# Expert mixture: shared chunks first, routed chunks added to the output by accumulating scatters

## What was changed

All 24 shared chunks come before the routed ones. Their result with the residual is stored to the output, 13 sequences before the wait for the dispatch and 3 after it. Each routed chunk's four scatters write to the output itself and add to what is there (`compute_op=ALU.add`); the destination is the token's row, the same for both choices. GpSimd waits for all stores before the first of them, and before each later chunk's for those of the chunk before (`sent`). `sums`, the pair loads and the pair additions are gone.

```diff
-    EARLY = 21
-    chunks = ([("shared", j) for j in range(EARLY)] + [("routed", i) for i in range(ROUTED)] +
-              [("shared", j) for j in range(EARLY, CHUNKS)])
+    chunks = [("shared", j) for j in range(CHUNKS)] + [("routed", i) for i in range(ROUTED)]
...
+    STORED_FIRST = B - 3
...
+                def store(b):
+                    sp.wait_ge(returned, shared_at[((b + 1) * TILES - 1) // SUB] + 1)
+                    sp.dma_start(out[b, 0:(TILES - 1) * P, :].rearrange("(c p) d -> p c d", p=P),
+                                 g.h[:, b * TILES:(b + 1) * TILES - 1, :]).then_inc(stored, 16)
+                    sp.dma_start(out[b, (TILES - 1) * P:T, :], g.h[0:LAST, (b + 1) * TILES - 1, :]).then_inc(stored, 16)
+
                 for i in range(WEIGHTS):
                     fetch_weights(i)
+                for b in range(STORED_FIRST):
+                    store(b)
                 sp.wait_ge(scattered, 16 * TOP * N)
                 for i in range(AHEAD):
                     fetch_rows(i)
+                for b in range(STORED_FIRST, B):
+                    store(b)
...
-                sp.wait_ge(kept, routed_at[ROUTED - 1] + 1)
-                for b in range(WEIGHTS):
-                    fetch_pair(b)
-                for b in range(B):
-                    store(b)
-                    if b + WEIGHTS < B:
-                        fetch_pair(b + WEIGHTS)
...
             @block.gpsimd
...
+                summed = out.rearrange("b t d -> (b t) d")
+                pool.wait_ge(stored, 32 * B)
                 for i in range(ROUTED):
                     pool.wait_ge(returned, routed_at[i] + 1)
+                    if i:
+                        pool.wait_ge(sent[(i - 1) % ROWS_IN], 16 * SUB * ((i - 1) // ROWS_IN + 1))
                     for q in range(SUB):
-                        pool.indirect_dma_start(out=sums, out_offset=bass.IndirectOffsetOnAxis(
+                        pool.indirect_dma_start(out=summed, out_offset=bass.IndirectOffsetOnAxis(
                             ap=row_in[:, i % ROWS_IN, q, P:P + 1].bitcast(U32), axis=0),
                             in_=gated[:, i % 2, q, :], in_offset=None,
-                            bounds_check=TOP * N * P - 1, oob_is_err=False).then_inc(sent[i % ROWS_IN], 16)
-                for b in range(B):
-                    pool.wait_ge(pair_in[b % WEIGHTS], 32 * (b // WEIGHTS + 1))
-                    pool.wait_ge(returned, shared_at[((b + 1) * TILES - 1) // SUB] + 1)
-                    h = g.h[:, b * TILES:(b + 1) * TILES, :]
-                    pool.tensor_tensor(h, h, pair_of(b)[:, :, 0, :], ALU.add).then_inc(summed, 1)
+                            bounds_check=B * T - 1, oob_is_err=False, compute_op=ALU.add).then_inc(sent[i % ROWS_IN], 16)
...
-                def add_pair(b):
-                    dve.wait_ge(summed, b + 1)
-                    h = g.h[:, b * TILES:(b + 1) * TILES, :]
-                    dve.tensor_tensor(h, h, pair_of(b)[:, :, 1, :], ALU.add).then_inc(added, 1)
```

More of the change, by code:

```diff
@@ L2369, in dispatch @@
         place = sb("place", [P, N])
-        dest = sb("dest", [P, TOP, N], I32)
+        dest = sb("dest", [P, N], I32)
         in_tile, in_all = ps("in_tile", [P, 2, 512]), ps("in_all", [P, 2, 512])
@@ L2397, in _ @@
                 pool.iota(order_i[:, :], [[1, ROUTED]], base=0, channel_multiplier=0).then_inc(made, 1)
-                for k in range(TOP):
-                    last = pool.iota(dest[:, k, :], [[TOP * P, N]], base=k, channel_multiplier=TOP)
-                last.then_inc(made, 1)
+                pool.iota(dest[:, :], [[T, B], [P, TILES]], base=0, channel_multiplier=1).then_inc(made, 1)
                 pool.wait_ge(made, CONSTANTS)
@@ L2459, in _ @@
                     then(dve.tensor_copy(by_batch(places[:, k, :]), by_tile(place[:, :])))
-                dve.tensor_copy(rows[:, :, P].bitcast(I32), dest[:, 0, :])
+                dve.tensor_copy(rows[:, :, P].bitcast(I32), dest[:, :])
                 dve.tensor_copy(by_batch(rows[:, :, P + 1]), by_tile(top[0][:, :]))
-                dve.tensor_copy(second[:, 0, :].bitcast(I32), dest[:, 1, :])
-                then(dve.tensor_copy(by_batch(second[:, 1, :]), by_tile(top[1][:, :])))
+                then(dve.tensor_copy(by_batch(second[:, :]), by_tile(top[1][:, :])))
                 then(dve.tensor_tensor(passed[:, :, :], order[:, :].unsqueeze(2).broadcast_to([P, ROUTED, E_N]),
@@ L2483, in _, with experts @@
                 last.then_inc(counted, 1)
-def experts(nc, g, records, slots, sums, rows, places, second, table, w1_hi, w1_lo, w2_hi, w2_lo, b1, b2, out):
+def experts(nc, g, records, slots, rows, places, second, table, w1_hi, w1_lo, w2_hi, w2_lo, b1, b2, out):
     N = B * TILES
     CHUNKS = N // SUB
-    EARLY = 21
     LAG, RING, UPS, WEIGHTS, ROWS_IN, AHEAD = 3, 4, 4, 4, 6, 4
-    chunks = ([("shared", j) for j in range(EARLY)] + [("routed", i) for i in range(ROUTED)] +
-              [("shared", j) for j in range(EARLY, CHUNKS)])
+    chunks = [("shared", j) for j in range(CHUNKS)] + [("routed", i) for i in range(ROUTED)]
     sizes = [(SHARED if kind == "shared" else 1) * UNIT for kind, _ in chunks]
@@ L2509, in experts @@
     EVAC, BACK, TURN = 1, 4, 4
-    LATE = starts[shared_at[EARLY]] + 10
+    STORED_FIRST = B - 3
     def last_of(m):
@@ L2534, in experts @@
             sem(s) for s in ("turned", "rounded", "split", "up_done", "gelu_done", "hi_done", "lo_done", "hid_used"))
-        kept, turned_back, returned, scattered, renamed, summed, added = (
-            sem(s) for s in ("kept", "turned_back", "returned", "scattered", "renamed", "summed", "added"))
+        kept, turned_back, returned, scattered, renamed = (
+            sem(s) for s in ("kept", "turned_back", "returned", "scattered", "renamed"))
         weights_in = [sem(f"weights_in{k}") for k in range(WEIGHTS)]
@@ L2539, in experts @@
         sent = [sem(f"sent{k}") for k in range(ROWS_IN)]
-        pair_in = [sem(f"pair_in{k}") for k in range(WEIGHTS)]
         stored = sem("stored")
@@ L2561, in up_bias @@
             return weights[:, i % WEIGHTS, 4 * HID_E + k:4 * HID_E + k + 1].bitcast(F32)
-        def pair_of(b):
-            return weights[:, b % WEIGHTS, 0:TILES * TOP * P].bitcast(F32).rearrange("p (c k d) -> p c k d", c=TILES, k=TOP)
         def down_bias(m):
@@ L2634, in _ @@
                         pool.wait_ge(scattered, 16 * N * k)
-                        pool.tensor_copy(rows[:, :, P:P + 1], second[:, 0, :].unsqueeze(2)).then_inc(renamed, 1)
-                        pool.tensor_copy(rows[:, :, P + 1:P + 2], second[:, 1, :].unsqueeze(2)).then_inc(renamed, 1)
-                        pool.wait_ge(renamed, 2)
+                        pool.tensor_copy(rows[:, :, P + 1:P + 2], second[:, :].unsqueeze(2)).then_inc(renamed, 1)
+                        pool.wait_ge(renamed, 1)
                     for n in range(N):
@@ L2782, in _ @@
                     split_hid(f)
-                    if f >= LATE and (f - LATE) % 2 == 0:
-                        add_pair((f - LATE) // 2)
                     if f == starts[m] + sizes[m] - TURN - 1 and m + 1 < len(chunks):
@@ L2794, in _ @@
                 give_back(len(chunks) - 1)
-                for b in range((ENDS - LATE + 1) // 2, B):
-                    add_pair(b)
 def mixture(nc, g, e, records, slots, out):
@@ L2804, in sb @@
             return ctx.enter_context(nc.sbuf_tensor(name, shape, dt))
-        sums = nc.dram_tensor("e_sums", (TOP * N * P, P), F32, kind="Internal").ap()
         rows = sb("e_rows", [P, N, RECORD])
         places = sb("e_places", [P, TOP, N], U32)
-        second = sb("e_second", [P, TOP, N])
+        second = sb("e_second", [P, N])
         table = sb("e_table", [P, ROUTED], I32)
@@ L2815, in mixture @@
             dispatch(nc, g, logits, rows, places, second, table)
-        experts(nc, g, records, slots, sums, rows, places, second, table, e.w1_hi, e.w1_lo, e.w2_hi, e.w2_lo, e.b1,
+        experts(nc, g, records, slots, rows, places, second, table, e.w1_hi, e.w1_lo, e.w2_hi, e.w2_lo, e.b1,
                 e.b2[:, 0:1], out)
```

## The computation

```python
def _L1_ffn_ref(x, gate_w, gate_b, sw1, sb1, sw2, sb2, rw1, rb1, rw2, rb2):
    ...
    hs = gelu(einsum('td,nfd->ntf', t, sw1) + sb1)            # 2 shared experts, hidden 512 each
    shared = einsum('ntf,ndf->td', hs, sw2) + sb2.sum(axis=0)
    probs = softmax(t @ gate_w.T + gate_b)
    top_v, top_i = top_k(probs, 2)
    cw = zeros_like(probs).at[arange(T)[:, None], top_i].add(top_v)
    hr = gelu(einsum('td,efd->etf', t, rw1) + rb1)            # 8 routed experts, hidden 512 each
    oe = einsum('etf,edf->etd', hr, rw2) + rb2
    routed = einsum('etd,te->td', oe, cw)
    return (shared + routed).reshape(b, s, d)

h = h + _L1_ffn_ref(_layernorm(h), ...)                       # h: (16, 748, 128), the output
```

## Where the time went without the edit

| | |
|---|---|
| time, median of 3 runs (lowest, highest) | 2807.96 us (2807.8, 2812.95) |
| profiled execution: its own time, its span | 2809.22 us, 2807.5 us |
| TensorE matmul busy, share of the span | 2448.3 us, 87% |
| VectorE busy | 2072.8 us, 74% |
| ScalarE busy | 1673.1 us, 60% |
| GpSimd busy | 1117.5 us, 40% |
| `e_slots` scatters (GpSimd, 192) | 194.4 us |
| `e_sums` scatters (GpSimd, 216) | 213.6 us |

### Its profile

How to read it: one execution, slowest core, us unless ns; L and a number is a source line. 1 busy time by engine, 2 the same in 40 slices (tenths; PEclk the granted TensorE clock), 3 DMA queues, 4 the chain that set the end, 5 groups by cost and what they waited for, 6 DMA issues and landing times. The chain is left out here.

```text
span 2807.5 us, 53033 instructions
## 1 busy us (share of the span) xinstructions
PE 2448.3 (87%) x16811; PEld 1866.7 (66%) x16811; DVE 2072.8 (74%) x3684; ACT 1673.1 (60%) x3132; POOL 1117.5 (40%) x1338
## 2 busy tenths in 40 slices
PE   8979699999999999556999978888559897999993
PEld 7969554444444444446999977888547676888882
DVE  4545589999999995795888876777665555887875
ACT  3336177777877778433666644444447665777772
POOL 0025003132323232335666633333336664665664
PEclk9989699999999999757999999999779998999997
DMA  3109623333333330451111105000021111777748
GB/s 83 38 9 344 161 41 60 59 59 59 59 58 56 53 55 15 107 193 31 37 37 37 37 19 206 0 0 0 1 83 45 42 43 58 232 247 239 238 150 262
DMA packets 161300, 249.23 MB, mean 89 GB/s; under 512 B 41644, under 2 KB 106901, under 8 KB 154232
## 3 DMA queue, kind: packets, MB, share of 16 engines
q1 hardware_dynamic: 128888, 208.77, 27.7%
q0 software_dynamic: 19712, 38.13, 4.6%
q10 hardware_dynamic: 12544, 0.39, 0.2%
HBM read 155.24 MB, written 93.41 MB: 89 GB/s over the span
## 5 line engine op out<-in xcount | busy, mean ns | idle before, releaser
L1054 ACT ACTIVATE probs<-score 128x748 f32<-128x748 f32 (+1 forms) x768 | 568.3, 794 | 116.6 <-PE score L879 115.2
L983 DVE TENSOR_REDUCE part_max<-to_dve 128x1 f32<-128x512 f32 (+1 forms) x768 | 479.8, 683 | 83.3 <-PE to_dve L860 82.9
L2752 DVE TENSOR_TENSOR m_hid_lo<-m_hid,m_hid_hi 128x512 fp32r<-128x512 f32 x408 | 289.5, 711 | 187.9 <-ACT m_hid_hi L2725 121.7
L860 PE MATMUL to_dve<-k_stack,q_stack 48*128 48x512 f32 (+3 forms) x1536 | 351.5, 367 | 19.7 <-DMA k_stack<-k_parts 18.8
L879 PE MATMUL score<-q_stack,k_stack 49*128 49x374 f32 (+1 forms) x1536 | 317.3, 389 | 3.1 <-ACT probs L1054 1.0
L916 PE MATMUL o_sum<-probs,v_sb 128*17 128x374 f32 (+1 forms) x3072 | 315.6, 483 | 0.1
L879 PEld LDWEIGHTS score<-q_stack,k_stack 49*128 49x128 f32 (+1 forms) x1536 | 162.0, 181 | 225.0 <-ACT probs L1054 199.7
L2648 POOL DMA_INDIRECT e_sums<-m_gated,m_row_in x216 | 213.6, 989 | 162.8 <-DVE m_gated L2770 104.8
L860 PEld LDWEIGHTS to_dve<-k_stack,q_stack 48*128 48x128 f32 (+1 forms) x1536 | 222.9, 187 | 78.5 <-DVE part_max L983 36.6
L781 POOL TENSOR_TENSOR o_rows<-o_raw,inverse 128x384 f32<-128x384 f32 x32 | 26.9, 842 | 588.9 <-DVE inverse L993 588.9
L2725 ACT CAST m_hid_hi<-m_hid 128x512 fp32r<-128x512 f32 x408 | 248.7, 610 | 0.0
(11 more groups left out here) (453 smaller groups left out, 6092.7 us busy)
## 6 DMA issues: line engine op xcount, KB each, us to landing
m_weights<-e_records SPq DMA_DIRECT2D x54, 1028.0 KB
q_stack<-q_parts SPq DMA_DIRECT2D x192, 93.5 KB, 3.1
k_stack<-k_parts SPq DMA_DIRECT2D x192, 93.5 KB, 4.2
e_slots<-blank SPq DMA_DIRECT2D x54, 260.0 KB, 3.7
m_row_in<-e_slots SPq DMA_DIRECT2D x54, 260.0 KB
m_weights<-e_sums SPq DMA_DIRECT2D x16, 640.0 KB
e_records<-l_parts SPq DMA_DIRECT2D x16, 512.0 KB, 4.1
v_rows<-v_out SPq DMA_DIRECT2D x16, 408.0 KB, 6.1
```

The costliest lines, as they stand in the source:

```text
L860: last = pe.matmul(ring[i % RING][0:ROWS[c], at_col:at_col + keys.stop - keys.start], q_stack[its_slot][rows, j, c * P:c * P + ROWS[c]], k ...
L983: dve.tensor_reduce(part_max[0:ROWS[c], k, j, c, 0:1], ring[i % RING][0:ROWS[c], :], AX.X, ALU.max).then_inc(used, 1)
L1054: act.activation(probs[0:n, s % 2, m, 2 * j:2 * j + 2, :], score[tile][0:n, :, 0:HALF], ACT.Exp).then_inc(tile_used, 1)
L2752: dve.tensor_tensor(hid_lo[:, f % RING, :], hid[:, f % RING, :], hid_hi[:, f % RING, :].bitcast(F32), ALU.subtract).then_inc(lo_done, 1)
```

## Expected

The prediction took GpSimd's loop of scatter issues, landing and restart to set the routed pace: first scatter near 2395 plus 54 chunks of 9.65 us (521 us), about 2915 us, range 2830 to 3000.

## On the chip

New time over old: 1.0542, so slower.

The changed kernel takes 2959.5 us (median of 8 runs, 2957.67 to 2966.46), the kernel before 2807.83 us (median of 8). The ratio is 1.0542 (95% interval 1.053 to 1.0553): 5.4% slower. The profiled execution's span is 2955.2 us, against 2807.5 before.

What follows compares the result with a forecast made beforehand.

Steps and rivals of the forecast that it cites:

- Direction and mechanism: Routed chunks' scatters on GpSimd: a landing enters a loop that only had issues; kernel slower, chance 0.89.
- The terms of the loop: Each routed chunk on GpSimd: issues 4.85 us, landing 4, restart about 0.8; 9.65 us instead of 6.4, 54 times.
- the four issues: A routed chunk's four scatters on GpSimd: 4.85 us from first start to last end.
- landing and restart: Between routed chunks on GpSimd: 4 us until the scatters have landed, about 0.8 us to start again.
- The landing: After a routed chunk's last scatter: 4 us until its writes have landed, chosen between 2.4 and 5.6 us.
- The start: Before the routed chunks: three shared chunks (39 us) fill a 20 us hole; last ends near 2382, first scatter near 2395.
- The tail: After the last scatter: pair loads, additions and stores, from 2735.5 until 2807 in the kernel before, wholly removed.
- A faster kernel: Routed chunks: landing and restart within 1.6 us, matmuls still set 6.4 us a chunk, end near 2750; chance faster 0.08.

## Afterwards

### Why it got slower, and what of the prediction held

**The main cause.** The routed chunks had been paced by TensorE at 6.46 us a chunk. The change made GpSimd the pacer, at 10.11 us, and 54 chunks of that make up the 195.5 us by which the stage of the routed chunks grew. The loop has two parts: four adding scatters, 7.5 us from first start to last end (ordinary ones 4.9), and 2.6 us until these have landed and the next can start. Both were isolated. Adding scatters to separate rows of a scratch tensor, which need no order, took 10.17 us a chunk with GpSimd's wait for the chunk before and 7.80 without it, where the time was 2830.4 us; ordinary scatters with the wait took 8.31 us and the kernel 2861.0 us; ordinary ones without it took 6.46 us, the old pace, and the kernel 2762.5 us. Against the old pace the wait alone costs 1.85 us a chunk and the adding form alone 1.34, but together 3.71: each alone still hides a part behind the matmuls.

**Direction and mechanism: held.** The forecast was slower, 2915 us in a range of 2830 to 3000, because a landing enters a loop that so far held only issues. 2959.5 us was measured, and the loop is there.

**The terms of the loop: mis-sized, and the errors partly cancelled.** The forecast gave 4.85 us for the four issues, taken from ordinary scatters; adding ones need 7.5 (1.65 us each in the mean, against 0.99). It foresaw a dearer landing for the adding write, but no dearer issue. For landing and restart it gave 4.8 us; 2.6 were measured. So the issue was 2.7 us too short and the rest 2.2 us too long, and that the period came out near is luck: 9.65 us a chunk was forecast and 10.11 came. This makes 22 of the 39 us between the forecast's sum (2395 + 521 = 2916 us) and the span; the start adds 12 and the end 5.5.

**The landing was read under the wrong load.** The forecast's landing of 4 us lay between 2.4 us, seen after the last scatter, and 5.6 us, seen once in mid-stage of the kernel before (the median of 47 such fetches of rows there is 4.5 us). In mid-stage the queues were never quiet: these windows of the kernel before hold one chunk's issues and the wait for their landing (busy time and instructions of each engine, granted clock, DMA share, GB/s).

```profile
2596.00:2600.85 4.85, 4.85 (x27) 4.09 (x26) 3.62 (x6) 3.60 (x7) 3.93 (x4) 1.00 0.74 235
2600.85:2606.45 5.60, 5.60 (x30) 4.66 (x29) 4.43 (x8) 3.89 (x7) 3.13 (x5) 1.00 0.75 258
```

In the changed kernel everything is released by the landing, the next weights too, and these are through when the next chunk's last scatter goes out. The same view of it, over one period:

```profile
2657.50:2661.00 3.50, 2.53 (x11) 1.71 (x10) 0.87 (x2) 3.12 (x6) 1.25 (x1) 1.00 0.42 38
2661.00:2664.50 3.50, 2.52 (x6) 2.04 (x7) 2.79 (x5) 0.26 (x1) 2.30 (x2) 0.64 0.68 191
2664.50:2667.70 3.20, 3.20 (x17) 2.70 (x17) 1.49 (x3) 1.39 (x3) 2.59 (x3) 0.86 0.84 246
2667.70:2671.20 3.50, 2.56 (x11) 1.72 (x10) 0.86 (x2) 3.10 (x6) 1.32 (x1) 1.00 0.43 38
```

The landing falls into the stretches with 38 GB/s, and takes 1.7 us. Without the wait, where the loads again run beside the scatters (DMA share 0.87 from 2450 to 2700), the same adding scatters landed late. Two rows of that kernel's chain of waits, from the start of the scatter, leave 7 us after its end:

```profile
2600.75 8.54 DMA e_sums<-m_gated,m_row_in
...
2624.16 8.70 DMA e_sums<-m_gated,m_row_in
```

That the load is the reason is the reading that fits these three cases; it was not isolated. The 2.4 us after the last scatter of the kernel before do not fall in line: the DMA share from there to the sync engine's next start is 0.04, so the load does not explain them.

**The start: 12 us too early.** The forecast had the last shared chunk end at 2382, with three shared chunks of 39 us in place of a 20 us wait of TensorE before the routed chunks, and the first routed scatter 13 us later, at 2395. It came at 2407. The 13 us held: VectorE takes up the last matmul result of the last shared chunk 13.2 us ahead of that scatter before the change and 13.3 after it (first two rows, before and after). What failed is the end of the first 21 shared chunks, read as 2343. The chain of waits leaves TensorE there for GpSimd's scatters, but its matmuls went on to 2351.65 (last two rows, before), and the 21st chunk was only finished after the wait. The bare idle time was 11.7 us. With drain and refill the wait cost 17.7 (the 21st shared chunk was added to `h` at 2380.35 before, at 2362.62 after), and the three shared chunks took 36.4 (the 24th was added at 2398.97). The difference is the 18.7 us by which the first scatter moved.

```profile
2375.12 0.75 DVE L2759 TENSOR_SCALAR m_made<-m_down,e_sb 128x512 f32<-128x512 f32 x1
2393.74 0.75 DVE L2733 TENSOR_SCALAR m_made<-m_down,e_sb 128x512 f32<-128x512 f32 x1
...
2351.25 0.40 PE L2691 MATMUL m_down<-m_hid_hi,e_w_lo 128*128 128x512 f32 x1
2363.38 0.90 PE L2668 MATMUL m_turn<-ident,m_row_in 128*128 128x128 f32 x3 [11.73 <-DMA m_row_in<-e_slots]
```

**The tail: nearly held.** All 72 us behind the last scatter, in which pairs were read back and added, were taken as gone; 5.5 stay, for the last landing and the end of the program.

**A faster kernel** would have needed, by the forecast, landing and restart within 1.6 us beside an unchanged issue. Both failed: 2.6 us, and an issue that by itself, at 7.4 us a chunk, is above the matmuls' 6.46.

The wait could not simply be left out of the changed kernel, as its destinations meet. The Trainium skill ("DMA: Bandwidth & Descriptors", the rules for kernel authors) says of an accumulating DMA that it "reads its destination and writes it later", that another write in between is lost, and that one is to wait for the earlier DMA's semaphore. No run here shows a lost addition.

### What to carry to other kernels

Before an ordinary scatter is replaced by an adding one, cost both of its prices: the issue on GpSimd (1.55 against 0.98 us for 128 rows of 512 bytes) and the order that two writes to one row need. Together they are a serial loop, to be compared with the period of what it feeds on: here 10.1 us against 6.5, which a saved tail of 66 us could not repay over 54 chunks. And where several waits end at one event, check by counting which operation belongs to which chunk before the named releaser is believed.

### What the runs showed of the hardware

An adding scatter moves the same bytes in far smaller packets. GpSimd's queue in the stretch of the 216 routed scatters (packets, MB, share of 16 engines), in the kernel before:

```profile
q0 software_dynamic: 6880, 12.28, 9.7%
```

and in the kernel after:

```profile
q0 software_dynamic: 30960, 12.30, 23.1%
```

That is 32 packets a scatter against 143, and 34 us of the 16 engines' time against 125 (9.7% of 347 us, 23.1% of 543).

A scatter that begins while VectorE runs one certain instruction is longer. This instruction, `m_hid_lo`, is a subtraction with both of its inputs in SBUF. In the changed kernel a scatter began at 2671.57 and took 1.98 us in place of 1.55; under it ran

```profile
2671.44 0.68 DVE L2726 TENSOR_TENSOR m_hid_lo<-m_hid,m_hid_hi 128x512 fp32r<-128x512 f32 x1
```

which ended 0.55 us after the scatter's start. Fifty of the 216 scatters of that kernel begin more than 0.15 us before the end of such an instruction. Each takes longer by what is left of it less 0.12 us (to within 0.05), that is by 0.13 to 0.46 us; the other 166 take at most 0.10 us more than 1.55, whatever else VectorE does. The same holds in the traces of the other kernels, except that 14 scatters (in the two with adding scatters to separate rows) which began within 0.04 us of the instruction's own start were not held up. The Trainium skill ("SBUF — State Buffer", who interferes with whom) has GpSimd share its SBUF ports with VectorE and be held up while these are taken. The extra time fits that; no run isolated the port.

TensorE was granted 0.87 of its full clock from 2450 to 2700 in the changed kernel, 1.00 in the kernel before, which is its upper level of 2.4 GHz. In the period from 2657.5 to 2671.2 shown above it was 0.64 in the stretch that follows TensorE's wait (1.95 us, until 2661.98), a mix of that level and the lower one of 1.2 GHz, and 1.00 before the wait. TensorE went on waiting for the scatters in each chunk, so the loop's length does not come from there.
